# Pairwise bilinear products: x tiles of the second batch half loaded up to 24 halves ahead, loads ordered by when their places are free, another table of adds

### What is the reference?

```python
# x: (2048, 32, 64) float32; kernel: (64, 496, 64) float32
row, col = np.triu_indices(32, k=1)          # 496 pairs of fields
p = x[:, row]
q = x[:, col]
out = jnp.einsum('bni,oni,bno->bn', p, kernel, q)   # (2048, 496)
```

### Which lines change?

The order of the loads: x tiles of the second batch half may be asked for 24 halves ahead of their first use (12 before), and their key is the half after the last use of their place. The key of a multiplier load is two halves later than before; what it waits for is the same. PLAN is another table: 45 halves with a chunk for ScalarE and GpSimd (50 before), 73 adds by GpSimd (65), 48 by DMA (56), 3 halves unadded (3). `lag_of` bounds the lag so that an unadded half is summed before its buffer is used again.

```diff
--- before.py
+++ after.py
@@ -20,6 +20,7 @@
 SKIPPED = 4
 SUM_LAG = 6
 LEAD = 12
+XLEAD = 24
 WLEAD = 6
 SCRATCH = 8192
 
@@ -94,8 +95,8 @@
 
 
 
-PLAN = ("UUGdGdgDgDggDgDgdGdGdgGdGdgDgDggDgDgdGdGddGdGdgDgDggDgDgdGdGdd"
-        "GdGdgDgDggDgDgdGdGdgGdGdgDgDggDgDgdGdGdgGdGdgDgDggDgDgdGdGdggu")
+PLAN = ("gugguGdGdGgDGggdGdgGggdGdgdGDggDgDgdGgdDGgGdDGdgGdgdGgdDggGgdG"
+        "gdgDgDggGdgDdGgDGgdDgdDgdGgDgDgggDgddGdgDGgdGdDggDGddGGdgggggu")
 DMA_ADDS = {m for m in range(NH) if PLAN[m] in "dD"}
 UNADDED = {m for m in range(NH) if PLAN[m] in "uU"}
 
@@ -158,10 +159,10 @@
             if (k, b) == (0, 0):
                 continue
             users = halves_with_tile(k, b)
-            free = max(halves_with_tile(k, 0)) if b else 0
-            out.append((max(free, min(users) - LEAD), min(users), ("x", k, b)))
+            free = max(halves_with_tile(k, 0)) + 1 if b else 0
+            out.append((max(free, min(users) - XLEAD), min(users), ("x", k, b)))
     for i in range(1, len(MULTIPLIERS)):
-        free = halves_with_multiplier(i - MBUF)[-1] if i >= MBUF else 0
+        free = halves_with_multiplier(i - MBUF)[-1] + 2 if i >= MBUF else 0
         need = halves_with_multiplier(i)[0]
         out.append((max(free, need - LEAD), need, ("multiplier", i)))
 
@@ -174,7 +175,10 @@
 
 def lag_of(m):
     lag = FIRST_LAGS[m] if m < len(FIRST_LAGS) else SUM_LAG
-    return min(lag, max(1, (NH - 1 - m) // 2 + 1))
+
+
+    kept = [q + P1BUF - 1 - m for q in UNADDED if q >= m]
+    return min([lag, max(1, (NH - 1 - m) // 2 + 1)] + kept)
 
 
 def build(nc, x, xm, w, out):
```

### Where does the old version spend its time?

The page is one execution under the profiler, slowest core; times in us unless marked ns, Lnnn a source line. Parts: engine busy times, 40 slices in busy tenths (PEclk is TensorE's granted clock), DMA queues, the critical chain, the costliest instruction groups (busy, mean ns, idle before and its releaser), DMA issues.

```text
span 583.8 us, 21275 instructions
## 1 busy us (share of the span) xinstructions
PE 556.6 (95%) x10000; PEld 208.0 (36%) x10000; DVE 513.7 (88%) x448; ACT 61.5 (11%) x66; POOL 466.4 (80%) x180
## 2 busy tenths in 40 slices
PE   7989999999999999998299999999999999999996
PEld 2322235443434433333154333333333333443332
DVE  3879999998998999996299999899999999999985
ACT  2101011011011001101001100110100200101100
POOL 2676998789888687997268799869798979898965
PEclk9989999999999999999599999999999999999999
DMA  8996499559588879779999976974595994695981
GB/s 289 405 298 146 102 222 221 121 109 234 113 190 209 184 154 241 195 187 273 339 274 265 310 155 137 229 181 113 116 230 126 209 234 104 130 222 133 239 213 37
DMA packets 38007, 115.15 MB, mean 197 GB/s; under 512 B 4000, under 2 KB 19872, under 8 KB 30752
## 3 DMA queue, kind: packets, MB, share of 16 engines
q0 software_dynamic: 8064, 58.72, 50.9%
q1 hardware_dynamic: 27696, 51.13, 26.0%
q10 hardware_dynamic: 2160, 3.93, 1.8%
HBM read 50.86 MB, written 4.19 MB: 94 GB/s over the span
## 4 chain that ended last, share of the span: by engine, by line
PE 80%; DMA 11%; DVE 4%; ACT 1%; POOLq 1%; POOL 1%; issue 1%; SPq 1%; ACTq 0%
PE tps L367 64%; PE rps L424 16%; DMA mult<-x_multipliers 7%; DVE prod L467 4%; DMA prod<-prod 2%; DMA xs<-x_t 1%; POOLq L185 1%; POOL prod L353 1%; ACT sums L299 1%; ACT prod L309 1%; ACTq L301 0%; SPq L275 0%; SPq L274 0%; SPq L255 0%; DVE sums L472 0%
## 5 line engine op out<-in xcount | busy, mean ns | idle before, releaser
L467 DVE TENSOR_TENSOR prod<-tps,mult 128x1024 f32<-128x1024 f32 x446 | 512.5, 1216 | 63.7 <-PE tps L367 46.5
L367 PE MATMUL tps<-xs,weights 64*32 64x512 f32 x7936 | 472.1, 595 | 18.2 <-DVE prod L467 13.4
L353 POOL TENSOR_TENSOR prod<-prod 128x2048 f32<-128x2048 f32 x65 | 298.2, 4591 | 51.8 <-DVE prod L467 49.6
L367 PEld LDWEIGHTS tps<-xs,weights 64*32 64x32 f32 x7936 | 163.1, 107 | 297.5 <-issue 137.2
L339 POOL TENSOR_TENSOR prod<-prod,mult 128x1024 f32<-128x1024 f32 x50 | 124.5, 2491 | 27.8 <-ACT prod L309 14.2
L424 PE MATMUL rps<-prod,ones_quad 64*32 64x512 f32 x2032 | 141.8, 591 | 3.7 <-DMA prod<-prod 1.8
L309 ACT ACTIVATE prod<-tps 128x1024 f32<-128x1024 f32 x50 | 51.3, 1025 | 448.2 <-PE tps L367 448.2
L351 POOL DMA_DIRECT2D prod<-prod x56 | 49.1, 877 | 30.4 <-DVE prod L467 27.0
L424 PEld LDWEIGHTS rps<-prod,ones_quad 64*32 64x32 f32 x2032 | 45.0, 107 | 70.8 <-issue 62.3
L299 ACT ACTIVATE sums<-rps 128x512 f32<-128x512 f32 x15 | 9.0, 598 | 70.2 <-PE rps L424 67.3
L436 PE MATMUL tps<-prod 64*32 64x512 f32 x32 | 3.7, 1057 | 1.5 <-DVE prod L454 1.5
## 6 DMA issues: line engine op xcount, KB each, us to landing
prod<-prod POOLq DMA_DIRECT2D x56, 1024.0 KB, 9.5
xs<-x_t SPq DMA_DIRECT2D x33, 512.0 KB, 13.4
weights<-w_t SPq DMA_DIRECT2D x124, 128.0 KB, 7.4
mult<-x_multipliers SPq DMA_DIRECT2D x15, 1024.0 KB, 12.0
sums_t<-sums ACTq DMA_DIRECT2D x15, 256.0 KB, 7.0
mult<-x_multipliers SPq DMA_DIRECT2D x4, 256.0 KB, 5.4
xs<-x_t SPq DMA_DIRECT2D x2, 256.0 KB, 4.0
sums_t<-sums SPq DMA_DIRECT2D x1, 256.0 KB, 2.6
```

Of the source, the lines that this page charges most:

```text
L353: nc.gpsimd.tensor_tensor(total, total, other, ALU.add).then_inc(added, 1)
L367: last = nc.tensor.matmul(tps[32 * q:32 * q + 32, buf, row, :], weights[E * row:E * row + E, slot, at:at + 32], x_part(row, tile_of(row, f ...
L467: nc.vector.tensor_tensor(into, tps[:, i % TBUF], multiplier(m, h, c), ALU.mult).then_inc(prod_ready, 1)
```

### What were the times without the change?

| what | value |
|---|---|
| time, median of 3 runs | 585.76 us (584.66 to 588.29) |
| profiled execution | 585.64 us, span 583.8 us, TensorE clock 0.985 |
| TensorE busy | 556.6 us (95%) |
| VectorE busy | 513.7 us (88%); idle 46.5 us for TensorE |
| GpSimd busy | 466.4 us (80%) |
| ScalarE busy | 61.5 us (11%) |
| DMA moved | 115.15 MB, mean 197 GB/s; adds by DMA 58.72 MB |
| pace of one half before the turn | 4.29 us (sums by TensorE began at 266.19, 270.49 and 274.78 us) |

### What did the forecast say?

It took one late transfer to bound the kernel at the turn, TensorE elsewhere. Sum: 585.8 - 15.2 + 1.5 + 1.5 + 0.5 - 1 = 573.1, taken as 572.5 us, range 567 to 579.

### Faster or slower?

Change in run time: -3.2%.

| | before | after |
|---|---|---|
| time, median | 585.28 us (584.66 to 588.29, 4 runs) | 566.92 us (566.35 to 567.45, 4 runs) |
| ratio, 95% interval | | 0.9676 [0.9641, 0.9712] |
| span of the profiled execution | 583.8 us | 565.0 us |
| granted clock of TensorE | 0.985 | 1.0 |

A forecast was written before the change was run, and what follows sets the result against it.

The forecast's parts named there:

- Step 1: At the turn, VectorE waits 14.76 us for half 62's multipliers, issued late at 274.37 us behind x loads on SyncE.
- Step 2: At the turn, issuing the multiplier load earlier removes about 15.2 us, with 1.5 us of residual wait left.
- Step 3: The new table costs 1.5 us at the start and 0.5 us elsewhere; less DMA adding gives back 1 us.
- Step 4: At the turn, not forecast separately: the new load order's terms, 15.2 us removed less 1.5 us of residual wait.
- Step 5: VectorE gets 6.1 us more, mostly inside its waits for TensorE; GpSimd plus 17 us on 466 of about 570.
- forecast other side: Fuller GpSimd falls behind in adds, TensorE waits in many places, its clock drops: 20 us, giving 592 us; slower 0.05.

### Why was the prediction wrong: the turn was sized right on a wrong cause, and the table was booked as a cost?

**The main cause.** Before, the DMA engines were overcrowded at the turn to the second half of the batch. The 1 MB load of the multipliers of half 59 was issued on time, at 259.86 us, and took 27.72 us to land. 13.0 us of that were free; VectorE waited 14.76 us for the rest, TensorE 13.12 us, and TensorE's clock was down for some microseconds after. Two things made the crowd: x tiles (five in the ten microseconds ahead of the load) and adds by DMA (two in the ten microseconds ahead of it, two more while it was on its way). The change thins both. With the order of loads alone the load landed in 16.4 us, TensorE waited 1.4 us, and the kernel took 0.9812 of the time before. With the table alone it landed in 15.6 us, TensorE waited 2.3 us, and the kernel took 0.9729. With both it landed in 10.4 us, nothing waited for it, and the kernel took 0.9676. Either one is enough to take nearly all of the long wait away. The bytes of the tiles were shown by themselves: with eight tile loads cut to a sixteenth of their size, issued at the same moments, the landing fell to 17.3 us. So were the adds: with two of them given to GpSimd it fell to 13.9 us, though a wait for weights came in its place later. How closely the tiles precede the load counts too: with one product of half 52 given back from GpSimd to VectorE, which let the tiles go 3.6 us earlier, it fell to 20.9 us.

**Why adds count so much.** The page of the kernel before gives both queues (packets, MB, share of 16 engines; the adds are in the first, SyncE's loads in the second):

```profile
q0 software_dynamic: 8064, 58.72, 50.9%
q1 hardware_dynamic: 27696, 51.13, 26.0%
```

and that of the changed kernel:

```profile
q0 software_dynamic: 6912, 50.33, 45.6%
q1 hardware_dynamic: 27696, 51.13, 27.6%
```

Worked out from the page before: 50.9% of 583.8 us over 56 adds is 5.3 us of all 16 engines for one add, and 26.0% over 51.13 MB is 3.0 us a MB for loads, 1.6 us for an x tile. By these averages, which are estimates, an add takes the engines longer than three x tiles. The Trainium skill says in "DMA: Bandwidth & Descriptors", section "Issuing engines are not separate DMA queues", that transfers started by SyncE, ScalarE or GpSimd all run on the same 16 DMA engines and interleave. The runs agree: moving two adds from GpSimd's queue made a load of SyncE's queue land 13.9 us sooner.

**Step 1, the reason of the wait: wrong.** The prediction took the load issued at 274.37 us for the late one, as the multipliers of half 62, held up on SyncE for 12 us. It had put the wait at half 62 without counting halves. The products of half 58, which that load waits for, were finished at 272.84 us and not near 262.5 us, so it was held up 1.5 us at most, and it landed at 292.6 us, after the wait had ended at 287.60 us. The chain of waits names the load that was waited for: issued at 259.86 us, landing 27.72 us later, for half 59. The fault was transfer time after the issue. In the changed kernel the load for half 62 went out at 270.90 us, not at 263 to 265 us as forecast, and nothing waited for it. The new order was credited with curing a late issue. That it cured a long landing was luck of the direction: it also takes the tiles out of the crowd.

**Step 2, the gain at the turn: right in size.** 15.2 us off and 1.5 us left over make 13.7; measured between the same two points of the work, 84.88 us before and 71.12 us after, 13.8 us. The kernel with the order of loads alone did it in 71.90 us, that with the table alone in 74.46. But the prediction gave all of it to the order, and said that the table only costs.

**Step 3, the table: the term that failed.** The prediction charged it 1.5 us at the start and 0.5 us elsewhere and gave it back 1 us for fewer adds by DMA, a net cost of 1 us. With the table alone the kernel took 0.9729 of the time before, some 16 us less. Of that, 10.4 us came at the turn, where the order alone would do as well, and 6.1 us ahead of the turn, where only the table gave a gain. The changed kernel was 3.2 us ahead by the first copy of sums and 6.5 us ahead just before the turn. The charge was real (in the changed kernel TensorE waited 1.4 us for the first add on GpSimd), but the add by DMA of half 3, which took 12.2 us, had cost more. With only that add given to GpSimd the first copy came 3.0 us earlier and the granted clock between 40 and 60 us went from 0.91 to 1.00; the kernel as a whole took 0.9972 of the time before, with an interval that reaches 1. Before, TensorE had waited 1.8 us for that add until 40.06 us, and the granted clock was 0.57 from 40 to 44 us and 1.00 from 44 to 48 us. The Trainium skill, "TensorE: Matmul & The Clock Gate", section "What's actually happening", says that the clock has only the two levels 1.2 and 2.4 GHz. By that, as an estimate, 0.91 is a mean of both, with TensorE at 1.2 GHz for some 3.6 us of those 20 (0.09 x 2 x 20 us), and the trace agrees: its 0.57 stands for nearly all of those four microseconds at 1.2 GHz. The other 3 us gained between the first copy and the turn were not isolated. Only 0.8 us of it shows as a wait of TensorE in the trace of before. The rest hides in time that counts as busy: the 16 halves from the second to the third copy took 71.27 us before and 69.06 us in the changed kernel, both at a granted clock of 1.00, and before has only 0.6 us of wait there.

**Step 4, order alone, had it been asked for.** By the prediction's terms it would have given 13.7 us; the order of loads alone gave 11.0, with 7 to 15 in the interval. Between the second and third copy it took 2.4 us more than before, and with the new table the same order lost nothing there. That the early tiles met adds by DMA is likely and not shown.

**Step 5, the extra work on VectorE and GpSimd: right.** VectorE's busy time rose from 513.7 to 518.4 us and GpSimd's from 466.4 to 483.7, and neither holds TensorE for long. In the changed kernel TensorE waits 2.2 us for GpSimd's adds in all and 1.3 us for VectorE's products:

```profile
PE tps L371 <- DMA xs<-x_t: 2.3, 2, 1.9
PE rps L428 <- POOL prod L357: 2.2, 2, 1.4
PE tps L440 <- DVE prod L458: 1.5, 1, 1.5
PE tps L371 <- DVE prod L471: 1.3, 1, 1.3
```

(us in total, times, longest.) The forecast other side, in which GpSimd falls behind and adds come late in many places, did not occur.

**Sum.** Forecast: 13.7 at the turn less 1.0 for the table, and 13.3 as the time was then rounded down. Measured: 13.8 at the turn, 6.5 ahead of it, 1.4 given back behind it, 18.8 in the span. No run explains the given-back part, mostly behind the sixth copy. The trace of the changed kernel has a load of multipliers there that was issued at 514.40 us and took 14.7 us to land, and TensorE waited 1.3 us behind it; before, TensorE's longest such wait in that part was 0.3 us.

### What carries over to other kernels?

When an engine waits for a load, first find that load's issue in the chain of waits. A late issue is cured by order, but a long landing by moving transfers of any queue away from that time, adds by DMA included. Count the units of work to a fixed point (here ScalarE's copies) before naming which unit waits, and compare versions by the intervals between such points. A wait taken out of a crowded stretch can return a few steps later: with two adds moved to GpSimd the wait of 13.1 us went, and one of 8.1 us for weights came in the next stretch, so that the kernel gained 0.7%.

### What did the runs show of the hardware?

- An accumulating DMA of 1 MB within SBUF took 5.3 us of all 16 DMA engines, a plain load of the same size 3.1 us (estimates from the shares of the two queues, before, as means over each queue).
- In these runs the time from issue to landing of a load depended far more on what else was under way than on its size: 1 MB of multipliers took 27.7 us before and a median of 10.6 us in the changed kernel; 128 KB of weights took 34.5 us in the kernel with two adds moved, where the median before is 7.4 us.
- Some issues took long in the crowd. An x tile's issue held SyncE for 0.43 us at 251.14 us, and for 3.85 us at 265.52 us, where the DMA share was 1.02, both in the kernel before.
